# A decoder layer with 32 routed experts: three blocks joined into one, experts written out, choices stored by expert

**Profile.** The page is one execution under the profiler, slowest core; times in us unless marked ns, Lnnn a source line. Parts: engine busy times, 40 slices in busy tenths (PEclk is TensorE's granted clock), DMA queues, the critical chain, the costliest instruction groups (busy, mean ns, idle before and its releaser), DMA issues. The chain is left out here.

```text
span 1139.4 us, 24827 instructions
## 1 busy us (share of the span) xinstructions
PE 988.0 (87%) x7200; PEld 920.2 (81%) x7201; DVE 721.9 (63%) x1944; ACT 608.3 (53%) x1545; POOL 600.1 (53%) x776
## 2 busy tenths in 40 slices
PE   5999999999999999999999978885999989989600
PEld 4888999999999999999999967765888888988500
DVE  3543445547657557658557575743787888787668
ACT  3555545455555545545545532132778777877612
POOL 1223443434655655565655676451666666666662
PEclk9999999999999999999999999988999999999955
DMA  5779655665556332232231284232566656655484
GB/s 158 216 200 228 182 170 148 175 183 157 178 186 204 122 92 86 66 113 70 63 120 54 90 294 130 72 120 68 160 172 182 177 162 176 184 171 156 123 360 155
DMA packets 153076, 174.40 MB, mean 153 GB/s; under 512 B 14229, under 2 KB 138396, under 8 KB 152864
## 3 DMA queue, kind: packets, MB, share of 16 engines
q1 hardware_dynamic: 142144, 148.04, 44.0%
q0 software_dynamic: 10848, 25.30, 6.2%
HBM read 102.45 MB, written 77.37 MB: 158 GB/s over the span
## 5 line engine op out<-in xcount | busy, mean ns | idle before, releaser
L848 POOL TENSOR_TENSOR fr_probs<-fr_probs,fr_causal 128x256 f32<-128x256 f32 x128 | 99.2, 775 | 320.2 <-ACT fr_probs L787 320.2
L783 ACT ACTIVATE fr_capped<-fr_ps_s 128x256 f32<-128x256 f32 x128 | 49.1, 384 | 218.8 <-PE fr_ps_s L657 218.8
L1547 POOL DMA_INDIRECT results<-ex_out,ex_number x130 | 128.8, 991 | 54.7 <-issue 54.7
L1133 DVE TENSOR_TENSOR fr_oT_lo<-fr_ps_oT,fr_oT_hi 128x256 fp32r<-128x256 f32 x128 | 54.2, 424 | 133.9 <-ACT fr_oT_hi L777 133.2
L840 POOL DMA_INDIRECT queues<-fr_rows,fr_place_i x96 | 98.2, 1023 | 32.1 <-issue 18.0
L857 POOL TENSOR_TENSOR fr_wo_lo<-fr_wo_raw,fr_wo_hi 128x256 fp32r<-128x256 f32 x128 | 93.2, 728 | 5.9 <-ACT fr_wo_hi L792 5.8
L832 POOL TENSOR_TENSOR fr_pairs<-fr_vT,fr_cT 128x256 f32<-128x256 f32 x128 | 82.4, 644 | 21.2 <-PE fr_ps_y L639 19.2
L638 PE MATMUL fr_ps_y<-fr_pairs,fr_toeplitz 128*128 128x256 f32 x256 | 80.0, 394 | 9.2 <-DVE fr_weighted L1145 6.9
L53 PE MATMUL fr_ps_acc<-fr_wo_hi,fr_oT_hi 128*128 128x256 f32 x256 | 82.4, 322 | 4.5 <-DVE fr_oT_lo L1133 4.0
L657 PE MATMUL fr_ps_s<-fr_qT,fr_kT 128*128 128x128 f32 x512 | 79.2, 277 | 4.2 <-ACT fr_qT L774 2.3
L900 DVE COPY fr_v<-fr_ps_qv 128x512 f32<-128x512 f32 x63 | 43.6, 692 | 61.8 <-PE fr_ps_qv L55 61.8
(11 more groups left out here) (259 smaller groups left out, 3348.7 us busy)
## 6 DMA issues: line engine op xcount, KB each, us to landing
queues<-filler SPq DMA_DIRECT2D x48, 516.0 KB, 5.7
ex_rows<-queues SPq DMA_DIRECT2D x65, 258.0 KB, 2.9
fr_wo_raw<-in_L_attn_w_out_dram SPq DMA_DIRECT2D x128, 128.0 KB, 2.1
fr_toeplitz<-padded_kernels SPq DMA_DIRECT2D x32, 512.0 KB, 4.7
results<-zero_row SPq DMA_DIRECT2D x24, 512.0 KB, 4.4
co_res<-results SPq DMA_DIRECT2D x8, 1536.0 KB, 17.6
ew_gate_up<-in_L_ffn_w_gate_dram SPq DMA_DIRECT2D x36, 176.0 KB
ew_gate_up<-in_L_ffn_w_up_dram SPq DMA_DIRECT2D x36, 176.0 KB
```

The costliest lines, as they stand in the source:

```text
L848: pool.tensor_tensor(half, half, causal[:].unsqueeze(1).broadcast_to([P, GB, N]), ALU.mult)\
L1133: dve.tensor_tensor(oT_lo[:], ps_oT[:, 0:T], oT_hi[:].bitcast(F32), ALU.subtract)\
L1547: pool.indirect_dma_start(results, bass.IndirectOffsetOnAxis(ap=number[h][:, a:a + 1], axis=0), out[h][a][:], None, bounds_check=results.s ...
```

**Old kernel.**

- median of 3 runs: 1141.35 us (1140.24 to 1142.9)
- profiled execution, its own time: 1141.08 us
- its span in the trace: 1139.4 us
- PE busy: 988.0 us, 87%
- PEld, DVE, ACT, POOL busy: 81%, 63%, 53%, 53%
- TensorE clock granted, mean: 0.961
- DMA packets, bytes: 153,076, 174.40 MB

**Computes.**

```python
x = layernorm(x + attention(x))              # 16 heads of 128, softcap 50, causal, gated
x = layernorm(x + long_convolution(x, ctx))  # 8 heads, FFT convolution of products of pairs
# FFN: every token goes to 6 of 32 experts, and to a shared expert
scores = softmax(x @ wg_router.T)
topk_w, topk_idx = top_k(scores, 6); topk_w = topk_w / sum(topk_w)
xe[expert, place] = x[token]                 # at most 768 tokens per expert
ye = (silu(xe @ w_gate) * (xe @ w_up)) @ w_down   # 256 -> 176 -> 256, per expert
y = sum_over_6(ye[chosen] * topk_w)
out = layernorm(x + y + shared_expert(x))
```

**Patch.** One `nc.Block` holds all: each engine runs its part of the front stage and then its part of the expert and combination stage. 62 blocks of rows (31 experts) are written out; a `Fori` over the third blocks (as many as there are) and the last expert's pair comes behind them. Tiles: six of loaded rows (two before), two of transposed rows (one), three of results (two). A token's six choices are stored in the order of the experts' numbers, so that column k of `results` is complete when expert 26 + k has ended; the columns are loaded one by one, three are added by VectorE to `base`, and three by TensorE in PSUM. The plan of the third blocks is a longer calculation on VectorE, now made between units of the shared expert.

```diff
 def build(...):
-        with nc.Block() as block:          # constants, on gpsimd and vector
-        front_stage(nc, identity[:], eps[:], x, ...)
-        expert_stage(nc, identity[:], queues, weights, plan[:], results)
-        combination_stage(nc, eps[:], base[:], results, out)
+        front, rows_scattered, results_filled, base_ready = front_stage(...)
+        back = expert_and_combination_stage(...)
+        with nc.Block() as block:
+            @block.sync
+            def _(sp):
+                front[0](sp)
+                back[0](sp)
...
 def front_stage(...):
+        def sort_choices(g):
+            dve.wait_ge(member_ready, g + 1)
+            step(dve.tensor_tensor(ranked[:], member[:], from_last[:]..., ALU.mult))
+            for b in range(GB):
+                last = dve.max(by_expert[:, b, :], ranked[:, b, :])
+            step(last)
+            step(dve.tensor_tensor(one_hot[:], from_last[:]..., by_expert[:, :, 0:TOP_K]..., ALU.is_equal))
         def weigh(g):
+            step(dve.tensor_tensor(picked[:], one_hot[:], expd[:]..., ALU.mult))
+            step(dve.tensor_reduce(top_expd[:]..., picked[:]..., AX.X, ALU.add))
...
+            if n == last_places + 1:
+                make_plan()
-            make_plan()                    # was behind all units
...
+def expert_and_combination_stage(...):
+    NB = PER_EXPERT * (E - 1)
+    NROWS, NOUT = 6, 3
+    def sync(sp):
+        for b in range(GB):
+            sp.wait_ge(rows_scattered[b], 16 * TOP_K * GROUPS)
+        extra = extra_count(sp)
+        for n in range(NB):
+            if n >= NROWS:
+                rows_freed(n - NROWS + 1)
+            load_rows(at(n), ...)
+            ...                            # the weights of expert e + 4 when expert e has ended
+        with sp.Fori(0, extra + 1) as j:
+            ...                            # rows and weights of one pair
+        for k in range(TOP_K - 1):
+            all_scattered(PER_EXPERT * (E - TOP_K + k + 1))
+            if k == 0:
+                sp.wait_ge(extra_landed, finished[0])
+            sp.dma_start(slots[k][:], results_in[:, :, k, :]).then_inc(slot_loaded[k], 16)
+        sp.wait_ge(extra_landed, finished[1])
+        for c in range(0, NPAIR, 2):
+            sp.dma_start(slots[TOP_K - 1][:, seqs, :], results_in[:, seqs, TOP_K - 1, :])...
+    def tensor(pe):
+        for n in range(2):
+            transpose_rows(at(n), n)
+        for n in range(NB):
+            sums(at(n), n % 2, banks_used=n >= 2)
+            if n + 2 < NB:
+                transpose_rows(at(n + 2), n % 2)
+            if n >= 1:
+                down(at(n - 1), (n - 1) % 2, first=n == 1)
+        down(at(NB - 1), (NB - 1) % 2)
+        with pe.Fori(0, extra + 1) as j:
+            ...                            # transposes, sums and down of one pair, in this order
+        for k in (TOP_K - 3, TOP_K - 2):
+            pe.wait_ge(slot_loaded[k], 16)
+            for c in range(NPAIR):
+                pe.matmul(ps_sum[c], ident, flat(slots[k][:, of_pair(c), :]), start=k == TOP_K - 3, stop=False)
+        for c in range(NPAIR):
+            pe.wait_ge(last_loaded[c // 2], 16)
+            pe.matmul(ps_sum[c], ident, flat(slots[TOP_K - 1][:, of_pair(c), :]), start=False, stop=True)...
+    def scalar(act):
+        for n in range(NB):
+            silu_of(at(n), n % 2)
+            if n + 2 < NB:
+                rowsT_out(at(n + 2), n % 2)
+            high_parts(at(n), n % 2)
+            if n >= 1:
+                results_out(at(n - 1))
+            ...                            # half of the high parts of expert e + 2
+    def vector(dve):
+        for n in range(NB):
+            multiply(at(n), n % 2)
+            if n + 2 < NB:
+                rowsT_low(at(n + 2), n % 2)
+            low_parts(at(n), n % 2, used=n >= 2)
+            take_number(at(n))
+            ...                            # a part of the low parts of expert e + 1
+        ...                                # the loop's pair
+        for k in range(TOP_K - 3):
+            dve.wait_ge(slot_loaded[k], 16)
+            for c in range(NPAIR):
+                add_to_base(k, c).then_inc(base_added, 1)
+        for c in range(NPAIR):
+            dve.wait_ge(choices_in_psum, c + 1)
+            dve.tensor_tensor(part, ps_sum[c], part, ALU.add).then_inc(total_ready, 1)
+            ...                            # statistics, mean, scale and shift as before
```

More of the change, by code:

```diff
@@ new lines, in front_stage @@
+    w_hi, w_lo = early.hi, early.lo
+    gate_w, up_w, down_w = shared.gate_w, shared.up_w, shared.down_w
+    x2T_again, silu, hidden = shared.x2T, shared.silu, shared.hidden
+    wo_raw = [s.sb(f"wo_raw{n}", [P, D]) for n in range(2)]
+    wo_hi, wo_lo = ([s.sb(f"wo_{part}{n}", [P, D], F32R) for n in range(2)] for part in ("hi", "lo"))
+    wg_hi, wg_lo = s.sb("wg_hi", [P, KB, H], F32R), s.sb("wg_lo", [P, KB, H], F32R)
+    wg_raw = s.sb("wg_raw", [P, KB, H])
+    xs = [s.sb(f"xs{n}", [P, GB, D]) for n in range(2)]
@@ new lines, in front_stage @@
+    member = s.sb("member", [P, GB, E])
+    earlier, ones = s.sb("earlier", [P, P]), s.sb("ones", [P, P])
+    before = s.sb("before", [P, B + 1, E])
+    place, over = s.sb("place", [P, GB, E]), s.sb("over", [P, GB, E])
+    place_k, place_i = s.sb("place_k", [P, GB, TOP_K]), s.sb("place_i", [P, 2, GB, TOP_K], U32)
+    tags = s.sb("tags", [P, B, TOP_K, 2])
+    rows = [s.sb(f"rows{n}", [P, TOP_K, W]) for n in range(GB)]
+    counts, listed = s.sb("counts", [1, E]), s.sb("listed", [1, 5, E + 2])
@@ new lines, in after_places, with in_frame @@
+    def after_places(n, at):
+        g = in_frame(n, at, 3)
+        if n == last_places:
+            return G - 1
+        return g if g != G - 1 else None
+    def in_frame(n, at, back):
+        g = n // H - back
+        return g if n % H == at and 0 <= g < G else None
+    units = [("gate_up", n) for n in range(NFB)]
+    for g in range(G):
+        more = range(NFB * (g + 1), min(NFB * (g + 2), G * NFB))
+        units += [("gate_up", n) for n in more[0:1]] + [("down", g)] + [("gate_up", n) for n in more[1:]]
@@ new lines, in front_stage @@
+    last_places = (G + 2) * H + 1
+    spread = ([NIT + n for n in (2, 3, 5)] + [NIT + 8 + n for n in (0, 1, 3, 4, 5, 7, 8, 9, 11, 12, 13, 15)]
+              + [NIT + 24 + n for n in (0, 1, 2)] + [last_places - 1] + [last_places + n for n in range(13)])
+    assert len(spread) == len(units) == 4 * G
+    units_at = {}
+    for n, unit in zip(spread, units):
+        units_at.setdefault(n, []).append(unit)
+    END = NIT + 3 * H + 4
+    x2T_loads_at = {}
+    for n, unit_list in units_at.items():
+        for kind, u in unit_list:
+            g = u // NFB + NXT
+            if kind == "gate_up" and u % NFB == NFB - 1 and g < G:
+                x2T_loads_at.setdefault(max(n, (g + 3) * H), []).append(g)
@@ new lines, in misc, with gate_up @@
+            if g is not None:
+                pe.wait_ge(x2T_ready, g + 1)
+                for b in range(GB):
+                    for k in range(KB):
+                        last = pe.matmul(ps_misc[:, b * E:(b + 1) * E], x2T[:, k, b * N:(b + 1) * N],
+                                         routerT[:, k, :], start=k == 0, stop=k == KB - 1, skip_group_check=True)
+                last.then_inc(logits_in_psum, 1)
+        def gate_up(u):
+            g, f = divmod(u, NFB)
+            at, size = FB[f]
+            if u == 0:
+                pe.wait_ge(shared_loaded, 16 * (2 + NFB))
+                pe.wait_ge(oT_lo_ready, NIT)
+            if f == 0:
+                pe.wait_ge(x2T_loaded[g % NXT], 16 * (g // NXT + 1))
+            if u >= 2:
+                pe.wait_ge(hidden_ready, u - 1)
+            for bank, w in ((gate_bank[u % 2], gate_w), (up_bank[u % 2], up_w)):
+                for k in range(KB):
+                    last = pe.matmul(bank[0:size, 0:T], w[:, k, at:at + size], x2T_again[g % NXT][:, k, :],
+                                     start=k == 0, stop=k == KB - 1)
+            last.then_inc(gu_in_psum, 1)
@@ new lines, in down @@
+        def down(g):
+            pe.wait_ge(hidden_ready, NFB * (g + 1))
+            if g >= 2:
+                pe.wait_ge(base_ready, g - 1)
+            elif g == 0:
+                pe.wait_ge(o_ready, NIT)
+            else:
+                pe.wait_ge(sum1_ready, G)
+            for b in range(GB):
+                for f in range(NFB):
+                    size = FB[f][1]
+                    last = pe.matmul(down_bank[g % 2][:, b * D:(b + 1) * D],
+                                     hidden[0:size, (NFB * g + f) % 4, b * N:(b + 1) * N], down_w[0:size, f, :],
+                                     start=f == 0, stop=f == NFB - 1, skip_group_check=True)
+            last.then_inc(down_in_psum, 1)
@@ new lines, in tensor @@
+        pe.wait_ge(ones_ready, 1)
+        x_transposes(0)
+        pe.wait_ge(xT_hi_ready, 1)
+        pe.wait_ge(xT_lo_ready, 1)
+        need(V0)
+        v_piece(ps_qv[:], 0)
```

(125 more changed lines are left out.)

2457 lines of the change are left out of this document (1146 added, 1311 removed).

**Estimate beforehand.** TensorE was taken as the limit in the blocks of rows, with time also in the passage and the end. 8 + 27 - 6 + 19 + 1 - 2 = 47, some 6 more for overlapping columns: 1090 us, within 1070 to 1118.

**Effect.** Faster: a run takes 3.7% less time than it did.

The kernel after takes 1099.36 us (median of 4 runs, 1098.28 to 1102.2) against 1141.7 us for the kernel before (1140.24 to 1142.9): a ratio of 0.9634, with an interval of 0.9611 to 0.9656. The profiled execution took 1102.2 us, its span is 1100.5.

What follows compares the result with a forecast made beforehand.

Steps and rivals of the forecast that it cites:

- waits for rows, transposed rows and loop registers: Blocks of rows: these make up the half microsecond between 4.33 and 3.85 us a block; longer rings and written-out code remove them.
- I take 3.9 us, not less: Blocks of rows: a block falls from 4.33 to 3.9 us, 62 x 0.43 = 27 us gained.
- The last pair, in the loop: End of the blocks of rows: the pair left in the loop, without overlap, gives back about 6 us.
- the rows can be loaded under the last units of the shared expert; I take 8 us off: Passage into the expert stage: TensorE's 9.61 us idle before the first rows shrinks by 8 us, the plan being made earlier.
- 2 back: Last group: sorting and weighing of choices costs VectorE some 2.5 us; 2 us given back.
- about 40 us behind the last scatter: 19 off: End: from last scatter to end of span 59 us become about 40, five columns starting about four blocks early.
- The rival: Written-out code delivered too slowly or VectorE and GpSimd stretching each other, 4.6 us a block, columns at half rate: 1150 us; slower 0.07.

**Why the prediction came out near, and where its terms failed.**

The total was inside the range: 1090 us forecast in 1070 to 1118, 1099.36 measured. That it came so near is in part luck: three of its terms were wrong by 13 to 24 us each, and two of them the other way from the third.

**The cause of the gain: rows that arrive before TensorE wants them, and no loop to turn.** A block fell from 4.39 to 3.67 us, and 43.2 of the 44.9 us between the first transposes and the last expert product were gained in the 61 spacings between the blocks that are written out. By the starts of TensorE's products, a block before lost 0.32 us waiting for rows and 0.24 at the start of the next block's sums; both are gone, and the rest is smaller steps between products, whose cause is open. Before, a load of rows was issued 3.2 us ahead of its transposes and took 2.8 us to land, in a queue that also issues the weights. After, the lead is 8.2 us and TensorE is busy 100 of 100 us (91.9 before). With four tiles of rows, one transposed tile and two of results, all written out, the lead is 4.0 us and a block takes 3.87 us; with six tiles of rows and three of results 3.67 us, with one transposed tile or two (1097.1 and 1099.36 us). With four tiles of rows but transposes two blocks ahead, TensorE waited 29.9 of 100 us for rows and a block took 5.73 us.

**What the loops and the second transposed tile were worth.** The forecast put the missing half microsecond down to "waits for rows, transposed rows and loop registers". The second transposed tile was worth nothing that the runs show. The loops were worth something, but less than the rows. In the kernel before, TensorE's queue reads a word of the plan at each turn of the outer loop, and the next product starts 1.0 us after the last one instead of 0.12: 0.11 us a block, some 7 us in all. With 48 of the 62 blocks put back into nested register loops that read no plan at a turn, the kernel with four row tiles took 1108.8 us, and 1106.8 written out, both at 3.87 us a block: TensorE started 0.18 us late at each turn and waited less for rows. In a kernel with transposes two blocks ahead, whose TensorE waited for rows in nearly every block, the same loops took the time from 1219.5 to 1227.76 us, by the ratios 7 us and clear of noise. The Trainium skill ("Runtime: NRT & Kernel Launch", section "Instruction fetch mechanics") names as one reason why runtime control flow is expensive that a taken branch whose target isn't among the instructions at hand stops the engine until they have been fetched. The traces agree that a turn costs time; that fetching is what it costs, no run here shows.

Two things stay open. The loops of the kernel before were not put back together with its two tiles of rows, so what they cost there is read from its trace alone. And the kernel with four row tiles differs from the kernel before also in the order of TensorE's `down` products, in how the splitting of the weights is dealt out over the blocks, and in the copy of the tags; no run took these apart.

**The step "I take 3.9 us, not less".** It was too high by 0.23 us a block, 14 us in all. It took a block "without a gap" of the kernel before for the floor, 3.85 us from one block's first product to the next one's. In such a block the second product still came 0.22 us after the first, and the products of the sums 0.118 us after each other, which are 0.12 and 0.113 after the change. And it took 4.33 us for the block before, as 260 us over an assumed 60 blocks, where the spacing is 4.39: 4 us more. The last pair, in the loop, was to give back 6 us and gave back 1.4: from VectorE's first product of the block ahead of it to that of the last block are 10.1 us, 8.7 before. These make up most of the 24 us by which this term was too small; another 2.4 us came at the first block, whose products started every 0.21 us before, at the lower clock level behind the idle time, and every 0.12 after.

**The step "the rows can be loaded under the last units of the shared expert; I take 8 us off".** Its mechanism held and its sum failed. The 9.61 us that TensorE idled for the first rows are gone. But the plan, which earlier took nine operations and 1.8 us behind TensorE's last product of the front (779.95 to 781.73 in the trace of before), is a longer calculation now and runs on VectorE in the middle of the shared expert: 18 operations on one partition, 7 us in one piece, of which three at 1 x 1024 elements take 1.21 us each. TensorE waited 5.97 us for VectorE behind it, and some dozen products after that ran at the lower of its two clock levels (granted 0.53; four of them 2.05 us, before the wait 1.03). With the plan's steps spread out, two to a unit, the kernel took 1088.43 us: by the ratios, making the plan in one piece had cost 9 us. The forecast did not price what an engine does with its work in order when 7 us are put in front of what another engine waits for.

**The step "2 back" for sorting.** It was priced as VectorE's time at the last group alone. Leaving the sort out, with the columns loaded late in both, took the kernel from 1106.88 to 1101.99 us, by the ratios 6 us, and brought the first transposes from 795.3 to 788.8 us, 4.3 us of it while the attention heads ran: it costs in earlier groups too. Another 5 to 6 us between the last head and the last store of the second mixing layer (88 us, 83 before) are in all kernels with the joined block; the run without sorting had them too, and their cause is open.

**The step "about 40 us behind the last scatter: 19 off".** It was 54, and 5 off; from the last expert product, 6.2. The terms as stated add up to some 46 us: 37 us for five columns less 16 for the four blocks that they start early, 7 for the last, and eight times 2.3 for VectorE. Two parts of it erred on the safe side: the columns came at about 350 GB/s, not 284, and VectorE's chain took 1.8 us a pair, not 2.3. What it left out is TensorE: the fourth and the fifth column and the sixth are added up there, 8.5, 6.9 and 7.0 us, the first of them in part at the lower clock level, and it could start only when the fourth had landed, at 1064.80 us. VectorE, which the forecast had starting at the last column's arrival (the first quarter of it landed at 1072.1, the last at 1076.3), sat idle for 17.73 us until the first sum was ready at 1081.30. Loading columns early is worth 10 us (1106.88 us with all of them loaded late), and sorting, which makes that possible, costs 6: storing by expert nets some 4 us, within the noise (0.9634 with both, 0.9673 with neither, and the intervals overlap).

**The rival** that was to end on the slower side did not happen: written-out code was delivered fast enough for 3.67 us a block, VectorE and GpSimd, busy 87 and 78 of 100 us, held up TensorE nowhere in the stretch shown, and the columns' pieces of 1 KB moved at 350 GB/s.

**What to carry to other kernels.**

Compare, for every load in a loop, the lead (issue to use) with the landing time: 3.2 us against 2.8 looked like overlap and left TensorE waiting 0.32 us in each block. Tiles added to the ring are no help if the consumer is moved ahead as well, or if each tile is held longer. Look also at what a loop does at its turn: a word read from memory there can stop an engine that is otherwise full. Work that moves off an idle gap lands in front of something: look at what its engine owes to others at the new place, and spread it in small steps there. When a stage is shared out to a second engine, put that engine's time on the path as well, from the moment its first operand arrives.

**What the runs showed of the hardware.**

- Operations on one partition are not cheap: 18 of them on VectorE took 7 us, half of it in three with 1 x 1024 elements of float32 at 1.21 us each, where 128 x 512 elements take 0.67 us; the other 15 took 0.06 to 0.24 us each.
- Register loops nested two deep on all five engines: a turn of the inner one delayed TensorE's next products by 0.18 us, and over 48 blocks of 3.87 us the kernel's time changed by 2 us, within the noise; over 48 blocks of 5.7 us, in which TensorE waited for each load, by 7 us. A turn of the outer loop of the kernel before, which reads a word of the plan, set TensorE's next product back by 0.9 us.
- Column loads in 1 KB pieces moved 347 GB/s in 1049 to 1074 us while little else ran, where the kernel before moved 418 GB/s in 1090 to 1110 us, loading the same results in 6 KB pieces. The DMA engines were full in both stretches (shares of 1.09 and 1.01). The Trainium skill ("DMA: Bandwidth & Descriptors", section "Specifications") gives a limit of about 358 GB/s for a core's share of HBM. The columns stay below it, but the 418 GB/s of the kernel before lie above it, so nothing here shows that it held the columns back.
